# The last two turns of an attention stage written apart, with chores moved beside the tiles of the FFN behind it

### What does this kernel compute?

```python
def ffn(x):                      # x: (8192, 128), 8 experts, 512 hidden
    logits = x @ gate_w.T + gate_b
    top1 = argmax(logits)
    for e in range(8):
        h = relu(x @ w1[e].T + b1[e])
        y = h @ w2[e].T + b2[e]
        out += where(top1 == e, y, 0)
    return out

def attn(X):                     # 16 heads of 8 channels; segments of 256 tokens
    # head h sees the tokens with number h % 4 (mod 4): 64 points of a segment
    probs = softmax(q @ k.T / sqrt(8))
    return probs @ v

x = x + 0.5 * ffn(layernorm(x))
x = x + attn(layernorm(x))
x = x + 0.5 * ffn(layernorm(x))
```

### Which lines change?

The pipeline of steps ends two turns earlier, and what was left of them is written out as a tail on each engine. On VectorE `list_tiles((1, 0))` stands directly behind the last shift of scores and ahead of the last two divisions (`normalise`). The layer-norm moments of chunks 12 to 15 and the taking of the last logits move into the chores beside tiles 4 to 8 of the second FFN, and the picking, ranking and placing of the last group move some six tiles later. ScalarE copies `att_T` in the tail, where VectorE did. GpSimd scatters 10 output tiles ahead of the last group's rows, before 14, and does two additions two places earlier and the last scaling of logits six places later. TensorE's gate product of the last chunk stands behind the first tile's hidden layer. The functions `normalise`, `shift`, `score`, `turn_probs`, `turn_attended`, `weigh_values`, `take_probs` and `weigh` hold what the bodies of `attention_step` held.

```diff
-    STEPS = range(-3, CHUNKS + 2)
-    LIST_TURN = CHUNKS - 1
+    STEPS = range(-3, CHUNKS - 2)
+    TAIL = CHUNKS - 2
...
         outs = [("out", f, i) for i in range(WORK)]
-        ahead = (0, 14)[f]
+        ahead = (0, 10)[f]
         pool_order += early + outs[:ahead] + final + outs[ahead:]
...
                    16: [("add", 11)], 20: [("add", 12)], 21: [("scale", (1, 2))], 22: [("add", 13)],
-                   26: [("add", 14)], 30: [("add", 15)], 34: [("scale", (1, LAST[1]))]}
+                   24: [("add", 14)], 28: [("add", 15)], 40: [("scale", (1, LAST[1]))]}
     row = pool_no["rows", (1, 0), 0]
     beside = {row + at: todo for at, todo in beside_rows.items()}
 
...
-    RANK_TILE = (8, 12)
+    RANK_TILE = (8, 18)
...
                     stage_weights(i)
+                if f == 1:
+                    take_attended(CHUNKS - 1)
                 for i in range(WORK):
...
+            def take_attended(c):
+
+                act.wait_ge(att_T_done, c + 1)
+                nc.scalar.activation(att_T[:], bank[0][:, 0:P], ACT.Copy).then_inc(att_T_copied, 1)
+
+            def attention_tail():
+
+                take_probs(CHUNKS - 2)
+                take_attended(CHUNKS - 3)
+                weigh(CHUNKS - 1)
+                take_probs(CHUNKS - 1)
+                take_attended(CHUNKS - 2)
...
+            def attended_moments(c):
+                dve.wait_ge(x2_ready, c + 1)
+                moments("ffn1", c)
...
+            def attention_tail():
+
+                group = (1, LAST[1] - 1)
+                normalise(CHUNKS - 3)
+                dve.wait_ge(scores_done, CHUNKS)
+                shift(CHUNKS - 1, 0)
+                shift(CHUNKS - 1, 1)
+                whole(list_tiles((1, 0)))
+                normalise(CHUNKS - 2)
+                whole(pick(group))
+                whole(place_rows(group))
+                normalise(CHUNKS - 1)
...
+            def last_logits():
+
+                for c in range(TAIL - 2, CHUNKS):
+                    attended_moments(c)
+                    yield
+                take_logits(last)
+                yield
+
             for j in STEPS:
                 attention_step(j)
                 for g in range(LAST[1]):
                     seen = sum(groups[1, g])
                     if j == seen + 2:
                         whole(pick((1, g)))
-                if j == LIST_TURN:
-                    whole(list_tiles((1, 0)))
+            attention_tail()
             last = (1, LAST[1])
-            take_logits(last)
             chores = {}
             by_tile([list_tiles((1, 1))] * 11, 0, chores, 3)
-            by_tile([pick(last)] * 5 + [list_tiles((1, LAST[1] - 1))] * 11, 4, chores)
+            by_tile([last_logits()] * 5, 4, chores, 1)
+            by_tile([list_tiles((1, LAST[1] - 1))] * 11, 9, chores)
+            by_tile([pick(last)] * 5, RANK_TILE[1] - 4, chores)
             by_tile([place_rows(last)] * 4 + [list_tiles(last)] * 11, RANK_TILE[1] + 2, chores)
             experts(1, chores)
...
-                    if i in chores:
-                        chores[i]()
+                    for chore in chores.get(i, ()):
+                        chore()
...
+            def attention_tail():
+
+                score(CHUNKS - 1)
+                turn_probs(CHUNKS - 2)
+                pe.wait_ge(shifted, 2 * CHUNKS - 1)
+                gate_attended(CHUNKS - 4)
+                turn_attended(CHUNKS - 3)
+                weigh_values(CHUNKS - 2)
+                pe.wait_ge(shifted, 2 * CHUNKS)
+                gate_attended(CHUNKS - 3)
+                turn_probs(CHUNKS - 1)
+                turn_attended(CHUNKS - 2)
+                rank((1, LAST[1] - 1))
+                weigh_values(CHUNKS - 1)
+                gate_attended(CHUNKS - 2)
+                turn_attended(CHUNKS - 1)
...
-            pe.wait_ge(logits_taken, phase_no[1, LAST[1]] + 1)
+            attention_tail()
             pe.wait_ge(routed, phase_no[1, LAST[1] - 1] + 1)
-            experts(1, {RANK_TILE[1]: lambda: rank((1, LAST[1]))})
+            pe.wait_ge(ctx_used, CHUNKS)
+
+            def rank_last():
+                pe.wait_ge(logits_taken, phase_no[1, LAST[1]] + 1)
+                rank((1, LAST[1]))
+
+            experts(1, {0: [lambda: gate_attended(CHUNKS - 1)], RANK_TILE[1]: [rank_last]})
 
 
 # ---- launch: one core; the inputs laid out as the program reads them ----
```

More of the change, by code:

```diff
@@ L624, in experts, with take_probs, weigh @@
                         deviation(("attn", 0))
+            def take_probs(j):
+                for s in range(2):
+                    act.wait_ge(probsT_done, 2 * j + s + 1)
+                    nc.scalar.activation(probsT[:, 4 * s:4 * s + 4, :], bank[6 + s][:, :],
+                                         ACT.Copy).then_inc(probsT_copied, 1)
+            def weigh(n):
+                for s in range(2):
+                    act.wait_ge(shifted, 2 * n + s + 1)
+                    part = probs[:, n % 2, 2 * s:2 * s + 2, :]
+                    nc.scalar.activation(part, part, ACT.Exp, scale=SCALE).then_inc(exp_done, 1)
+            def take_attended(c):
[7 more added lines that the diff above has]
+                take_attended(CHUNKS - 2)
             def attention_step(j):
@@ L646, in attention_step @@
                     copy_chunk("attn", j + 3)
[L647 to L651, removed]
+                if j >= 0:
+                    take_probs(j)
                 if 0 <= j + 2 < CHUNKS:
@@ L663, in attention_step @@
                         nc.scalar.activation(exp_first[:], cst[:, C_IDENT:C_IDENT + 1], ACT.Exp)
[L664 to L668, removed]
+                if j + 1 >= 0:
+                    weigh(j + 1)
             for c in range(CHUNKS):
@@ L995, in experts, with normalise @@
                     take_moments(WORK - 1)
-            def attention_step(j):
[L999 to L1016, removed]
+            def normalise(n):
+                dve.wait_ge(ctx_done, n + 1)
+                if n >= 2:
+                    dve.wait_ge(att_T_done, n - 1)
+                    dve.wait_ge(x2_ready, n - 1)
+                mine = attended[:, n % 2]
+                got = bank[6][:, 0:R * ROWS * PAIR].rearrange("p (w d) -> p w d", d=HEAD_DIM + 1)
+                done(nc.vector.reciprocal(inv_sum[:], got[:, :, HEAD_DIM]))
+                own()
+                nc.vector.tensor_tensor(mine, got[:, :, 0:HEAD_DIM],
+                                        inv_sum[:].unsqueeze(2).to_broadcast([P, R * CLASS_HEADS, HEAD_DIM]),
+                                        ALU.mult).then_inc(ctx_used, 1)
@@ new lines, in attended_moments, with shift @@
+            def attended_moments(c):
+                dve.wait_ge(x2_ready, c + 1)
+                moments("ffn1", c)
+            def shift(n, s):
+                sc = classes[:, 2 * s:2 * s + 2, 0:CLASS_HEADS * SEQ].rearrange("p r (h q) -> p r h q", q=SEQ)
+                m = row_max[:, 8 * s:8 * s + 8].rearrange("p (r h) -> p r h", r=2)
+                done(nc.vector.tensor_reduce(m, sc, AX.X, ALU.max))
+                own()
+                nc.vector.tensor_tensor(
+                    probs[:, n % 2, 2 * s:2 * s + 2, :].rearrange("p r (h q) -> p r h q", q=SEQ), sc,
+                    m.unsqueeze(3).to_broadcast([P, 2, CLASS_HEADS, SEQ]), ALU.subtract).then_inc(shifted, 1)
@@ L1017, in attention_step @@
+            def attention_step(j):
+                if j >= 1:
+                    normalise(j - 1)
+                if j >= 2:
+                    attended_moments(j - 2)
+                if j + 1 >= 0:
                     dve.wait_ge(scores_done, j + 2)
@@ L1026, in attention_step @@
                         next(placing)
[L1028 to L1041, removed]
+                if j + 1 >= 0:
+                    shift(j + 1, 0)
+                    shift(j + 1, 1)
                 if 0 <= j + 2 < CHUNKS:
@@ L1056, in attention_step @@
                     last.then_inc(v_ready, 1)
-                if 0 <= j - 1 < CHUNKS:
+                if j >= 1:
                     dve.wait_ge(att_T_done, j)
@@ L1245, in experts, with score @@
                         load_experts(i)
-                    if i in chores:
-                        chores[i]()
+                    for chore in chores.get(i, ()):
+                        chore()
                 for i in range(WORK - AHEAD, WORK):
                     output(i)
+            def score(n):
+                pe.wait_ge(q_ready, n + 1)
+                pe.wait_ge(k_ready, n + 1)
+                if n >= 1:
+                    pe.wait_ge(shifted, 2 * n)
+                else:
+                    pe.wait_ge(y_summed, WORK)
+                for r in range(R):
+                    rows_r = slice(r * CLASS_CH, (r + 1) * CLASS_CH)
+                    for b in range(2):
+                        s = slice(b * SEQ, (b + 1) * SEQ)
+                        last = nc.tensor.matmul(classes[s, r, 0:CLASS_HEADS * SEQ], q_T[rows_r, s],
```

(44 more changed lines are left out.)

### What did one profiled run look like?

The page is one execution under the profiler, slowest core; times in us unless marked ns, Lnnn a source line. Parts: engine busy times, 40 slices in busy tenths (PEclk is TensorE's granted clock), DMA queues, the critical chain, the costliest instruction groups (busy, mean ns, idle before and its releaser), DMA issues.

```text
span 452.8 us, 13379 instructions
## 1 busy us (share of the span) xinstructions
PE 410.4 (91%) x3915; PEld 389.6 (86%) x3915; DVE 315.0 (70%) x1234; ACT 334.3 (74%) x976; POOL 309.5 (68%) x359
## 2 busy tenths in 40 slices
PE   4999899999999999979988888839799999999993
PEld 4999899999999999957776666729799999999993
DVE  3679497997666666648989999876678655555551
ACT  2222498888888888689998878427688888888871
POOL 2357777777777777685050887888777776777764
PEclk9999999999999999989999999568999999999998
DMA  8991524154444214830000101031533315421110
GB/s 221 340 347 61 131 73 117 63 145 127 103 107 111 65 54 128 240 99 9 2 4 1 45 27 58 20 97 36 151 102 103 106 57 148 122 73 40 42 46 12
DMA packets 54245, 43.39 MB, mean 96 GB/s; under 512 B 9853, under 2 KB 48002, under 8 KB 54176
## 3 DMA queue, kind: packets, MB, share of 16 engines
q1 hardware_dynamic: 44816, 24.41, 20.7%
q0 software_dynamic: 8640, 17.52, 11.4%
q10 hardware_dynamic: 720, 0.61, 0.5%
HBM read 23.82 MB, written 19.62 MB: 96 GB/s over the span
## 4 chain that ended last, share of the span: by engine, by line
PE 67%; DVE 8%; POOL 8%; DMA 7%; issue 4%; ACT 2%; SPq 1%; POOLq 0%; DVEq 0%; ACTq 0%
PE classes L1223 27%; PE bank L1212 18%; PE classes L1212 9%; DMA sorted_rows<-x_sb,rows 5%; POOL sorted_rows L557 4%; PE bank L1202 3%; PE bank L1260 2%; PE bank L1158 2%; DMA tile_rows<-sorted_rows 1%; DVE probs L1034 1%; PE bank L1330 1%; DVE row_max L1032 1%; POOL x_sb L513 1%; DMA x_sb<-in_x 1%; PE classes L1286 1%
## 5 line engine op out<-in xcount | busy, mean ns | idle before, releaser
L557 POOL DMA_INDIRECT sorted_rows<-x_sb,rows x128 | 125.3, 979 | 59.4 <-issue 20.9
L1223 PE MATMUL classes<-w_sb,hT 128*128 x1136 | 149.5, 275 | 0.4 <-DVE y_rows L965 0.4
L1223 PEld LDWEIGHTS classes<-w_sb,hT 128*128 128x128 f32 x1136 | 137.7, 192 | 0.6 <-issue 0.6
L596 ACT ACTIVATE hT<-bank,stage_w 128x128 f32<-128x128 f32 x380 | 108.5, 370 | 32.5 <-PE bank L1212 31.7
L1212 PE MATMUL bank<-xT,stage_w 128*128 128x128 f32 x760 | 102.5, 279 | 1.3 <-ACT stage_w L614 0.8
L1212 PEld LDWEIGHTS bank<-xT,stage_w 128*128 128x128 f32 x760 | 94.3, 195 | 1.9 <-issue 0.9
L614 ACT ACTIVATE stage_w<-w_pack 128x516 f32 x142 | 91.6, 649 | 5.5 <-DVEq L917 5.1
L565 POOL DMA_INDIRECT out_x<-y_rows,tile_rows x71 | 70.8, 997 | 25.9 <-issue 12.4
L565 POOL DMA_INDIRECT x<-y_rows,tile_rows x71 | 70.6, 995 | 24.7 <-DMA x<-y_rows,tile_rows 9.2
L951 DVE COPY xT<-bank 128x128 f32<-128x128 f32 x142 | 40.8, 289 | 64.6 <-PE bank L1202 62.4
L596 ACT ACTIVATE hT<-classes,stage_w 128x128 f32<-128x128 f32 x188 | 53.7, 370 | 16.5 <-PE classes L1212 16.2
(11 more groups left out here) (132 smaller groups left out, 518.9 us busy)
## 6 DMA issues: line engine op xcount, KB each, us to landing
tile_rows<-sorted_rows SPq DMA_DIRECT2D x142, 68.0 KB
x_sb<-x SPq DMA_DIRECT2D x16, 268.0 KB, 5.3
x_sb<-in_x SPq DMA_DIRECT2D x16, 256.0 KB, 7.3
w_pack<-in_w SPq DMA_DIRECT2D x8, 256.0 KB
sorted_rows<-x_sb,rows POOLq DMA_INDIRECT x128
w_sb<-in_w SPq DMA_DIRECT2D x8, 256.0 KB, 6.1
sorted_rows<-filler SPq DMA_DIRECT2D x17, 68.0 KB
x<-y_rows,tile_rows POOLq DMA_INDIRECT x71
```

Source lines behind the costliest of these rows:

```text
L557: pool.indirect_dma_start(out=sorted_rows, out_offset=bass.IndirectOffsetOnAxis(ap=rows[k][:, t:t + 1], axis=0), in_=x_sb[:, groups[k][0] ...
L596: last = nc.scalar.activation(hT[:, n % HIDDEN, c, :], bank[n % HIDDEN][:, c * P:(c + 1) * P], ACT.Relu, bias=stage_w[:, n % WEIGHT_SLOTS, ...
L1223: last = nc.tensor.matmul(bank[4 + n % 2][:, 0:D], hT[:, n % HIDDEN, c, :], w2_sb[:, bass.ds(expert[i], 1), c, :], start=(c == 0), stop=(c ...
```

### How long did it take before?

| | |
|---|---|
| median of three runs | 456.74 us |
| the profiled execution | 454.67 us, span 452.8 us |
| PE busy | 410.4 us (91%) |
| DVE busy | 315.0 us (70%) |
| ACT busy | 334.3 us (74%) |
| POOL busy | 309.5 us (68%) |
| POOL in 290 to 296, 321 to 350, 380 to 410 us | busy 4.89 of 6, 22.29 of 29, 21.98 of 30 us |
| PE in 296 to 305 us | busy 1.52 of 9 us, granted clock 0.63 |
| last output DMA issued by POOL | 447.45 us, 0.98 us long |

### What happened to the run time?

The edit cost 0.67% of the run time.

The kernel takes 458.9 us (median of 11 runs, 457.24 to 460.79) against 455.71 us before (median of 11, 454.08 to 457.19); the ratio is 1.0067, with a 95% interval of 1.005 to 1.0084. The profiled execution has a span of 458.2 us, that of before 452.8 us. About 1.2 us of this difference arose before the code that was changed: one scatter DMA of attention stands at 282.85 in the trace before and at 284.05 in the trace after, with the same work ahead of it. That is within the spread of either kernel's runs. The profiled executions also lie apart from the medians: 454.67 us before, 1.0 us under its median, and 460.02 us after, 1.1 us above its own. So the two traces differ by 5.4 us where the kernels differ by 3.2 us.

What follows compares the result with a forecast made beforehand. The prediction took GpSimd's end as the bound: 3 us given back by an earlier TensorE against 5.5 us of new wait for the logits, summing to +2.5 us and a forecast of 458.4 us, range 454.5 to 461.0.

Steps and rivals of the forecast that it cites:

- The first list made right behind the last shift of scores starts TensorE 5.4 us earlier: End of attention: the first x_stage comes at 298.9 instead of 304.29, so TensorE starts 5.4 us earlier.
- The end of the list: First list of tiles on VectorE, put straight behind the shift: ends near 292.6, its rows there by 297.
- 298.9 was forecast: Tail of attention: its chain from division to last division ends near 298.9, when the first x_stage is expected.
- An earlier TensorE can give back no more than about 3 us, since GpSimd is full behind it: Second FFN: GpSimd's DMAs run without a break from 331.86 to near 435; only about 3 us of waiting remain.
- GpSimd waits 5 to 6.5 us for the logits: Last scaling of logits: GpSimd gets there at 314.9, the logits beside tile 8 at about 321; before, no wait.
- The time comes to 458.4 us, slightly slower and within half a per cent: Whole kernel: 458.4 us against runs before of 454.6 to 456.8; within half a per cent had chance 0.45.
- the class given as likeliest: Whole kernel: within half a per cent, chance 0.45, against slower 0.40 and faster 0.15.
- If the logits come at 323 and the rows of tile 24 late, it takes 461 us: Slow case: chores crowd VectorE, tile 8's logits come at 323, tile 24's rows late; 461 us.
- TensorE has slack, even with a microsecond or two of stall at tile 40, and ends near 441: End of the second FFN: TensorE ends near 441 even with a microsecond or two of stall, and has slack.
- Ten output scatters ahead of the last group's rows, for 14, change the order of GpSimd's work, not the amount: GpSimd's outputs in the second FFN: ten ahead instead of fourteen change the order of its work, not the amount.

### Why was the prediction right about the cause and near on the time, but too small on the wait and wrong on where TensorE ends?

**What made the kernel slower.** GpSimd runs the second FFN's scatters at one per 1.29 us in a fixed order and is the engine that ends last. The change put the last logits beside tile 8, at 323.74, while GpSimd was ready to scale them behind its scatter of 315.60, so it idled for 7.67 us. Before the change it had no wait there and waits of only 3.0 us beyond the usual 0.3 us at its very end, behind the last tiles. 7.7 less 3.0 is 4.7 us by the traces; the medians differ by 3.2 us. With the scaling put behind eight more scatters, so that GpSimd met the logits at 327.15 without waiting, the kernel took 452.65 us instead of 458.9, and 3.1 us less than before the change. So by the medians the wait was worth 6.3 us and the earlier start 3.1 us, and their difference is the 3.2 us that the kernel lost. Some 0.7 us of both may belong to the scatters, which were slightly shorter in the execution without the wait (0.97 us for 0.98), for no known reason.

**The first list made right behind the last shift of scores starts TensorE 5.4 us earlier.** The mechanism held and the size in part: the first tile was staged at 300.40 against 304.29, 3.9 us earlier, or 5.1 us without the 1.2 us by which this trace was already late ahead of the changed code. The end of the list was put at 292.6. From the end of the last shift at 289.4, the 3.68 us that the list took before (296.26 to 299.94) give 293.1, and it ended at 293.90; this did not matter, as VectorE's own work behind it ended last, near 300.4, where 298.9 was forecast. Less of the head start reached tile 8, which was staged only 3.25 us earlier (4.4 us on the same count): TensorE's first two hidden groups lasted 2.05 and 1.97 us at a granted clock of 0.50, where before only the first did.

**An earlier TensorE can give back no more than about 3 us, since GpSimd is full behind it.** This held. When the wait was taken away, the kernel gained 3.1 us over the one before, not 5.4, and its last scatter left 2.7 us after the last result (445.27 against 442.53), for 1.6 us before the change. One reading behind it was wrong: GpSimd was said to run without a break from 331.86 to near 435, but it stands still once in this stretch of the trace before, for 1.61 us:

```profile
384.80 1.09 POOL L565 DMA_INDIRECT out_x<-y_rows,tile_rows  x1 [1.61 <-issue]
```

A gap of this kind, 0.86 to 1.61 us, stands in all the traces, so the difference between the kernels hardly depends on it.

**GpSimd waits 5 to 6.5 us for the logits.** Right in kind, too small in size: it waited 7.67 us. The forecast had the logits at about 321 and GpSimd's place reached at 314.9; they came at 323.74 and 316.56. GpSimd was later by 1.7 us, 1.2 us of it upstream of the change. The logits were later by 2.7 us: tile 8's rows came with a head start of 3.25 us in place of 5.4, and from tile 8's staging to the logits it took 7.4 us, 1.0 more than to the chore that was taken as their place (6.4 us), as four groups of moments of 0.86 us stand in between. Another 0.5 us is the logits' own 0.28 us and the time until GpSimd moved, from 323.74 to 324.23, which the forecast left out.

**The time comes to 458.4 us, slightly slower and within half a per cent.** It came to 458.9 us, 0.67% above the kernel before (interval 0.5 to 0.84%), so the direction held and the class given as likeliest just missed. The forecast added 5.5 us of wait to 3 us of gain, +2.5 us; by the medians the two were 6.3 and 3.1 us, +3.2 us. Its base, 455.9 us, was not stated; the median of three runs known then was 456.74 us, that of eleven is 455.71 us. By the traces the wait was 2 us larger than its term and would have given +4.7 us, so some of the closeness is luck. Only one execution of each kernel was profiled, and how the others differ from it is open.

**If the logits come at 323 and the rows of tile 24 late, it takes 461 us.** The first half of this came true, at 323.74. The second did not: TensorE has no stall between tile 8 and tile 40, and the time stayed at 458.9 us.

**TensorE has slack, even with a microsecond or two of stall at tile 40, and ends near 441.** The slack is real, but the end was off by over 7 us. The step that failed is the price of the stall: it was 2.31 us, the half clock behind it cost about 2.9 us more (6.58 us from 382.20 to 388.78 for a sequence of matmuls that takes 3.68 us at full clock), and with the slow restart in between 6.0 us were lost. So the last output was in SBUF at 448.7. It still did not set the end. With 8 output scatters ahead of the last group's rows instead of 10, tile 40 came in time, the last output was there at 441.9, and the kernel took 459.35 us, no less than with the stall.

**Ten output scatters ahead of the last group's rows, for 14, change the order of GpSimd's work, not the amount.** That held as far as it was tried: 8 instead of 10 left the time at 459.35 us.

**Was it the chores, or the rewritten tail?** No. With all chores in place, GpSimd's scaling put later and its wait gone, the time was 452.65 us. With the tail and the early list kept, and the moments, the logits and GpSimd's order put back as before, it was 454.15 us, which can't be told from the kernel before (ratio 0.9972, 0.9938 to 1.0007).

### What carries over to other kernels?

Before work is moved later on one engine, look up who consumes it and when that consumer's fixed order arrives there: here VectorE and TensorE gained 3.9 us at the start, and GpSimd paid 7.67 us for it. The engine to protect is the one whose gaps are nearly all at its minimum over the last stretch, even when its busy share is the lower one (76% here, at one scatter per 1.29 us); an earlier start elsewhere is worth only the waits that this engine still has, 3.0 us here. When a chore must move later, move its place in the consumer's order behind the time at which the producer is now done: with the scaling begun at 327.15, 3.4 us behind the logits at 323.71, nothing waited.

### What did the runs show of the hardware?

GpSimd's indirect DMAs are at full pace at a busy share of 76% (38.01 of 50 us from 394 to 444 after the change). Most that scatter 128 rows show 0.95 to 0.98 us, and the next mostly starts 0.30 us after, whatever is named as its releaser, so the usual period is 1.26 to 1.29 us in all five traces. The Trainium skill, page "Perfetto Trace Analysis", section "DMA Instruction — SWDGE (GPSIMD)", says that the profiler's end of such an instruction is when the last descriptor is written, not when the data has moved. The trace after the change fits: GpSimd's last scatter ends at 453.82, the DMA engines are still active between 454.4 and 455.0 (a share of 0.04), and the span ends at 458.2.

A stall of 2.31 us at tile 40 cost TensorE 6.0 us with the half clock behind it, at a granted clock of 0.50. The stalls of 1.73 to 2.15 us at tile 8, in all five traces, were followed by matmuls at full clock, with a granted clock of 1.00 from 316 to 324.

In all five traces GpSimd starts output 24 of the second FFN (counted from 0) late, 0.86 to 1.61 us after the one ahead of it ended instead of 0.30, at times from 384.80 to 393.20 and with different releasers named. What causes it was not looked into.
